# Turning attention tiles two slots later, slope in the activation, and a last step of its own, in a two-layer graph kernel

## The chip, the cores and the metric

The kernel runs on one core of one Trainium2 chip. The time is the device time of one execution in microseconds (us). The engines are TensorE (PE; its weight loads, PEld, overlap its matmuls), VectorE (DVE), ScalarE (ACT), GpSimd (POOL) and SyncE (SP), which only issues DMAs here. TensorE has two clock levels, 1.2 and 2.4 GHz; the profile gives the granted clock as a share of the higher one.

## The reference

For 16 graphs of N = 512 nodes with D = 256 features, two layers run one after the other, all in fp32:

```
# layer 0: 8 heads of 64, attention with the adjacency added
dots = q @ k.T * 64 ** -0.5             # per head, masked
attn = softmax(dots) * 0.33 + 0.33 * adj + 0.33 * exp(-adj)
x1   = layernorm(x + concat(attn @ v) @ W_out + b_out)
# layer 1: three hops over edge weights
Xw   = x1 @ Wv + bv                     # sj, si: two products with Xw
e    = leaky_relu(sj[None, :] + si[:, None], 0.2)
A    = adj * exp(e);  T = A / A.sum(-1)
H    = x1 @ Wk0 + T @ x1 @ Wk1 + T @ T @ x1 @ Wk2 + biases
out  = layernorm(x1 + relu(H))
```

## The kernel before

Large products are done in three matmuls each, on a rounded high part and a low part of both operands (hi times hi, hi times lo, lo times hi). ACT writes the high part (L688), DVE the low part (L875), and only then can PE use the operand. Such tiles are called x_hi and x_lo, k_hi and k_lo and so on.

The program is written out in full, one instruction stream for each engine, with semaphores between them. It goes in **steps**: one ahead of the first graph, one for each of the 16 graphs, and a last one. A step has 32 **slots**. A slot is one unit of layer 0's attention for the step's graph: one head and one of four tiles of 128 query rows (128 by 512 scores). In the same slots layer 1 of the graph before runs as **jobs**, and the first two products of the next graph. Each engine goes through the slots in order and does what is due in them. What is due is fixed by tables of (slot, name, index): `LAYER0_JOBS`, `LAYER1_JOBS` and `NEXT_JOBS` for products on PE, whose result ACT and DVE take a slot later, and `*_SIDE` for the rest. The fraction of a slot number only orders jobs inside a slot.

A unit u goes through this chain:

- `score_pair` on PE (L584), for units u and u + 1 together in every second slot, into two score banks. It waits until `negated_scores` has read both banks for the pair ahead.
- `negated_scores` on DVE in slot u (L844): scaled, masked scores into `probs`, and the row's extreme into `exp_bias`.
- `exponent` on ACT in slot u + 1 (L747), with the row sum.
- `add_edges` on DVE in slot u + 1 (`NORM_LAG`): the reciprocal of the sum (L853) and then probs times reciprocal plus `edge_row` (L857). The reciprocal waits for the exponent of the same unit.
- `turn` on PE in slot u + 2: four transposes of 128 by 128 (L594) that wait for L857 of this unit.
- `take_turned` on ACT in slot u + 3 (L755): copy from PSUM.
- `weigh` on PE (L617), for four units at once, seven slots after the last of them.

`probs` has four buffers. Products go through three PSUM banks (`RING`) in turn.

The edge weights of layer 1, for each of four row tiles: `source_score` on PE; `edge_score` on ACT (L710, adds the column's score); `leaky` on DVE (L914, the larger of the score and 0.2 times it); `alpha_exp` on ACT (L714); the product with the adjacency on POOL (L1033); and the split `alpha_split` into edge_hi (ACT, L721) and edge_lo (POOL, L1027). `diffuse2` multiplies them with hop_hi and hop_lo, which come from `hop12`, and `diffuse1` does it again. At the end of a graph come `moments1` (DVE), the root (POOL, L996, L998) and `normalize1` (ACT, L730, four tiles), then one store (L419).

`edge_row`, the adjacency part of layer 0, is made ahead by ACT (L702), POOL (`edge_sum`, L1022) and DVE (`edge_mask`, L887). POOL's program waits at its top for the bias `b_out`, which only `add_bias` (L1005) reads.

## Time and profile before

| what | value |
|---|---|
| time, median of 3 runs | 1646.32 us (1643.53 to 1646.58) |
| profiled execution | 1640.66 us |
| its span, first to last instruction | 1638.9 us |
| mean granted clock | 0.976 |
| PE busy | 1513.6 us (92%) |
| DVE busy | 1382.1 us (84%) |
| ACT busy | 1088.0 us (66%) |
| POOL busy | 365.4 us (22%) |

The span lies 1.76 us inside the profiled execution, and the execution 5.66 us under the median of the runs. Busy time of PE counts overlapped matmuls once. In a wait, the engine, tile and line on the left stood idle for the event on the right; "issue" means that nothing in the profile shows what it waited for. In lines ahead of a graph's first L844, the start of the program and the first graph are kept apart from the steady graphs, since layer 1 and layer 0 run beside each other only from the second graph on.

### The profile page before, as it was taken

The numbers are of one execution on the slowest core, as the hardware profiler recorded it, in microseconds if no ns is written. First come the engines' busy times: TensorE is split into PE (matmuls) and PEld (weight loads), VectorE is DVE, ScalarE is ACT, GpSimd is POOL, SyncE is SP. The second block draws the span as 40 slices with busy tenths as digits, with TensorE's granted clock in tenths as the row PEclk, the third lists the DMA queues.
The fourth block names the chain that finished last, engine by engine and source line by source line (L and its number), as shares of the span: only waits on it lengthen the run. The fifth ranks groups of instructions, "written<-read, shape, count | busy, mean of one in ns | idle before, by whom it ended". The sixth has DMA issues, their size and how long they took to land.

```text
span 1638.9 us, 29460 instructions
## 1 busy us (share of the span) xinstructions
PE 1513.6 (92%) x10060; PEld 1131.6 (69%) x10060; DVE 1382.1 (84%) x3931; ACT 1088.0 (66%) x2433; POOL 365.4 (22%) x326
## 2 busy tenths in 40 slices
PE   6889999999999999999999999999999999999966
PEld 4557777767776767777767777677777767777755
DVE  5878979798897988979798898988979798897944
ACT  4767667586666767667586666767667577666732
POOL 1012213141131312213141131313113141120302
PEclk9999999999999999999999999999999999999987
DMA  4101010110101102011110102011110110100100
GB/s 143 67 20 54 26 49 27 54 40 27 41 27 54 40 28 59 20 55 27 54 39 27 45 23 67 27 45 43 33 41 27 54 40 27 54 14 27 27 14 13
DMA packets 45156, 65.34 MB, mean 40 GB/s; under 512 B 3536, under 2 KB 23632, under 8 KB 45008
## 3 DMA queue, kind: packets, MB, share of 16 engines
q1 hardware_dynamic: 45008, 63.46, 12.8%
q8 instruction: 82, 1.34, 0.3%
q14 instruction: 66, 0.54, 0.1%
HBM read 55.06 MB, written 8.39 MB: 39 GB/s over the span
## 4 chain that ended last, share of the span: by engine, by line
DVE 37%; issue 34%; PE 24%; ACT 2%; POOL 1%; SPq 1%; DMA 0%; ACTq 0%; DVEq 0%; POOLq 0%
DVE probs L857 8%; PE job_bank L465 5%; PE job_bank L466 5%; PE job_bank L467 5%; PE out_bank L617 4%; DVE x_lo L875 3%; PE score_bank L584 3%; PE turned_bank L594 3%; DVE hop_lo L875 2%; DVE edge L914 2%; DVE row_inv L853 2%; DVE exp_bias L844 2%; DVE hop L943 2%; DVE k_lo L875 2%; DVE y L954 2%
## 5 line engine op out<-in xcount | busy, mean ns | idle before, releaser
L747 ACT ACTIVATE probs<-probs,exp_bias 128x512 f32<-128x512 f32 x512 | 369.8, 722 | 211.2 <-DVE exp_bias L844 211.1
L857 DVE SCALAR_TENSOR_TENSOR probs<-probs,row_inv,edge_row 128x512 f32<-128x512 f32 x512 | 453.2, 885 | 18.2
L844 DVE CUSTOM_DVE_ANT_0 probs<-score_bank,column_bias,row_neg_scale 128x512 f32<-128x512 f32 x512 | 381.7, 746 | 102.2 <-issue 74.1
L755 ACT ACTIVATE turned<-turned_bank 128x512 f32<-128x512 f32 x512 | 303.6, 593 | 181.8 <-PE turned_bank L594 181.8
L594 PE MATMUL turned_bank<-ident,probs 128*128 128x128 f32 x2048 | 297.9, 277 | 35.0 <-DVE probs L857 34.9
L594 PEld LDWEIGHTS turned_bank<-ident,probs 128*128 128x128 f32 x2048 | 236.0, 141 | 94.2 <-DVE probs L857 62.5
L1022 POOL TENSOR_TENSOR edge_row<-edge_row,adj_row 128x512 f32<-128x512 f32 x64 | 83.4, 1304 | 604.5 <-ACT edge_row L702 585.7
L617 PE MATMUL out_bank<-turned,value 128*64 128x256 f32 x1536 | 188.6, 388 | 0.0
L465 PE MATMUL job_bank<-hop_hi,edge_hi 128*128 128x256 f32 (+1 forms) x512 | 153.1, 299 | 18.5 <-DVE hop_lo L875 14.6
L584 PE MATMUL score_bank<-k_hi,q_hi 64*128 64x512 f32 x512 | 128.6, 498 | 35.5 <-DVE k_lo L875 29.8
L467 PE MATMUL job_bank<-hop_hi,edge_lo 128*128 128x256 f32 (+1 forms) x512 | 145.4, 284 | 0.0
L466 PE MATMUL job_bank<-hop_lo,edge_hi 128*128 128x256 f32 (+1 forms) x512 | 145.0, 283 | 0.0
L617 PEld LDWEIGHTS out_bank<-turned,value 128*64 128x64 f32 x1536 | 102.3, 137 | 58.4 <-issue 16.3
L465 PE MATMUL job_bank<-x_hi,wqkv_hi 128*128 128x512 f32 x256 | 118.6, 463 | 16.6 <-DVE wqkv_lo L795 9.4
L465 PEld LDWEIGHTS job_bank<-hop_hi,edge_hi 128*128 128x128 f32 x512 | 97.4, 190 | 44.8 <-issue 27.0
L1033 POOL TENSOR_TENSOR edge<-edge,adj_t 128x512 f32<-128x512 f32 x64 | 88.5, 1393 | 172.4 <-ACT edge L714 172.4
L584 PEld LDWEIGHTS score_bank<-k_hi,q_hi 64*128 64x128 f32 x512 | 48.3, 184 | 110.0 <-issue 62.1
L466 PE MATMUL job_bank<-x_lo,wqkv_hi 128*128 128x512 f32 x256 | 107.0, 418 | 0.0
L467 PE MATMUL job_bank<-x_hi,wqkv_lo 128*128 128x512 f32 x256 | 106.9, 418 | 0.0
L996 POOL TENSOR_TENSOR rstd<-var,neg_half 128x4 f32<-128x4 f32 x32 | 32.5, 1017 | 333.5 <-DVE var L869 333.5
L1027 POOL TENSOR_TENSOR edge_lo<-edge,edge_hi 128x512 fp32r<-128x512 f32 x64 | 96.6, 1519 | 39.6 <-ACT edge_hi L721 39.6
L584 PE MATMUL score_bank<-k_hi,q_lo 64*128 64x512 f32 x512 | 103.4, 398 | 0.0
(125 smaller groups left out, 3144.9 us busy)
## 6 DMA issues: line engine op xcount, KB each, us to landing
adj_row<-in_adj_dram SPq DMA_DIRECT2D x16, 1024.0 KB, 6.4
adj_t<-in_adj_t_dram SPq DMA_DIRECT2D x64, 256.0 KB, 2.7
x_turned<-in_x_t_dram SPq DMA_DIRECT2D x16, 512.0 KB, 4.4
mix<-in_x_dram SPq DMA_DIRECT2D x16, 512.0 KB, 4.0
out_dram<-y SPq DMA_DIRECT2D x16, 512.0 KB, 3.1
adj_t<-in_L_gnn_W_qkv_dram SPq DMA_DIRECT2D x2, 512.0 KB, 5.8
mask_in<-in_nodemask_dram SPq DMA_DIRECT2D x16, 64.0 KB, 3.4
edge<-in_L_gnn_W_qkv_dram SPq DMA_DIRECT2D x1, 512.0 KB, 8.2
```

The costliest lines, as they stand in the source:

```text
L465: nc.tensor.matmul(dst, a_hi, b_hi, start=(n == 0), stop=False)
L466: nc.tensor.matmul(dst, a_hi, b_lo, start=False, stop=False)
L467: last = nc.tensor.matmul(dst, a_lo, b_hi, start=False, stop=(n == len(pairs) - 1))
L584: last = nc.tensor.matmul(score_bank[head][:, :], q[rows, pair % 2, cols], k[rows, pair % 2, :], start=(step == 0), stop=(step == 2))
L594: last = nc.tensor.transpose(turned_bank[u % 2][:, tile(j)], probs[:, u % BUFS, tile(j)], ident[:, :])
L617: last = nc.tensor.matmul(out_bank[head * DH:(head + 1) * DH, cols], weights, turned[:, head, j, cols], start=(j == 0), stop=(j == NT - 1))
L747: nc.scalar.activation(half, half, ACT.Exp, bias=exp_bias[:, u % 2:u % 2 + 1], scale=-1.0, accum_out=row_sum[:, i:i + 1]).then_inc(exp_wri ...
L755: nc.scalar.activation(turned[:, u % 2, :, i * P:(i + 1) * P], turned_bank[u % 2][:, :].rearrange("p (j i) -> p j i", j=NT), ACT.Copy).the ...
L844: nc.vector.tensor_tensor_reduce(out=probs[:, u % BUFS, :], in0=score_bank[u % 2][:, :], in1=column_bias[:, :], scale=row_neg_scale[:, i:i ...
L857: nc.vector.scalar_tensor_tensor(out=probs[:, u % BUFS, :], in0=probs[:, u % BUFS, :], scalar=row_inv[:, i:i + 1], in1=edge_row[:, tile, : ...
L875: nc.vector.tensor_tensor(low, whole(plan, name, index), f32(high), ALU.subtract).then_inc(split_written.sem, 1)
L1027: nc.gpsimd.tensor_tensor(edge_lo[:, index, :], weights, f32(edge_hi[:, index, :]), ALU.subtract).then_inc(edge_split.sem, 1)
```

## The change

Eight things are changed together.

- **Lags.** `TURN_LAG` is new: `turn` runs in slot u + 4 (was u + 2) and `take_turned` in u + 5. `NORM_LAG` is 2: L857 of unit u moves to slot u + 2, and its reciprocal, now `invert_sum`, stays in slot u + 1 and waits there. `probs` gets six buffers. `weigh` stays.
- **Slope.** `leaky` goes; `edge_score` uses ACT's Prelu with the slope 0.2.
- **Tables.** Most numbers of the tables are new. Among them: key 0 of the next graph goes from slot 30 to 29, the edge scores are spread over slots 16 to 19, alpha_split 3 goes from slot 21 to 22, moments1 from 30 to 29.
- **Last step.** It has tables of its own and six banks. The last heads are split and multiplied in halves (`head_half`), `diffuse2` runs with the source tile j outside and the four row tiles inside (`diffuse_rows`), the products with the adjacency go from POOL to DVE, and both normalizations are shared by ACT (tiles 0, 2) and DVE (tiles 1, 3).
- **Last store.** Four stores, one for each tile as it is done, take the place of one.
- **Wait for b_out.** It moves from POOL's top to the first `add_bias`.
- **Idle matmuls.** 36 transposes of the identity at the start of PE, 16 matmuls of 512 columns after `out_product` and 8 after `diffuse2` in the last step. Nobody reads their results.
- **Setup.** The jobs of the first graph that prepare weights are spread otherwise.

```diff
 NEXT_JOBS = [
-    (27.75, "query", 0), (30.5, "key", 0)]
+    (26.75, "query", 0), (29.25, "key", 0)]
 
...
-    (16, "edge_score", 0), (16, "leaky", 0), (16, "edge_score", 1), (16, "edge_score", 2), (16, "alpha_exp", 0),
-    (16, "leaky", 1), (16, "alpha_exp", 1), (17, "edge_score", 3), (17, "leaky", 2), (17, "leaky", 3),
...
+    (16, "edge_score", 0), (16, "alpha_exp", 0), (17, "edge_score", 1), (17, "alpha_exp", 1),
+    (17, "alpha_split", 0), (18, "edge_score", 2), (19, "alpha_exp", 2), (19, "edge_score", 3),
...
+    (21.5, "hop12", 0), (22.75, "hop12", 1), (23.25, "hop12", 2), (23.5, "hop12", 3), (23.75, "diffuse2", 0),
...
-NORM_LAG = 1
+NORM_LAG = 2
+TURN_LAG = 4
+WEIGH_LAG = 7
 RING = 3
+EARLY = 36
+LAST_RING = 6
 X_BIAS_SLOT = 14
+AFTER_OUT = 16
+AFTER_DIFFUSE = 8
...
+        self.ring = LAST_RING if self.last else RING
+        offset = 0 if self.last else self.offset
+        self.bank = {j[1:]: (n + offset) % self.ring for n, j in enumerate(self.jobs)}
...
-    BUFS = 4
-    assert UNITS == len(SLOTS) and UNITS % BUFS == 0 and NT == 4 and KT == 2 and HT == 4 and HOPS == 3 and N == 512
...
-            store_graph(B, B - 1)
-            out_stored.wait(sp, B, 1, 16)
+            rows = out[bass.ds(B - 1, 1)].rearrange("b (t p) d -> p (b t) d", p=P)
+            for t in range(NT):
+                sp.wait_ge(last_rows[t], 1)
+                sp.dma_start(rows[:, t, :], y[:, t, :]).then_inc(last_stored, 16)
...
+            for _ in range(EARLY):
+                nc.tensor.transpose(turned_bank[0][:, 0:P], ident[:, :], ident[:, :])
...
+            def diffuse_pair(dst, i, j, width, stop):
+
+                cols, moving = tile(i), (hop_hi[:, j, 0:width], hop_lo[:, j, 0:width])
+                nc.tensor.matmul(dst, edge_hi[:, j, cols], moving[0], start=(j == 0), stop=False)
+                nc.tensor.matmul(dst, edge_hi[:, j, cols], moving[1], start=False, stop=False)
+                return nc.tensor.matmul(dst, edge_lo[:, j, cols], moving[0], start=False, stop=stop)
+
...
+                if name == "diffuse2":
+                    for j in range(NT):
+                        split_ready(plan, s, "hop12", j)
+                        edge_split.wait(pe, s, j + 1)
+                        for i in range(NT):
+                            last = diffuse_pair(banks[i], i, j, width, j == NT - 1)
+                            if j == NT - 1:
...
+            def keep_clock(count):
+
+                for _ in range(count):
+                    nc.tensor.matmul(turned_bank[0][:, :], wqkv_hi[:, 0, 0, 0:P], wqkv_hi[:, 0, 0, :], start=True, stop=True)
...
+                        diffuse_rows(plan, s, name)
+                        if name == "diffuse2":
+                            keep_clock(AFTER_DIFFUSE)
...
+                if plan.last and (name, index) == ("out_product", 1):
+                    turned_written.wait(pe, s, UNITS, back=1)
+                    keep_clock(AFTER_OUT)
...
-                    last = nc.tensor.transpose(turned_bank[u % 2][:, tile(j)], probs[:, u % BUFS, tile(j)], ident[:, :])
+                    last = nc.tensor.transpose(turned_bank[u % 2][:, tile(j)], unit_probs(s - back, u)[:, tile(j)], ident[:, :])
...
+                        dst = score_bank[0] if plan.last and half == 1 else out_bank
...
-                    if plan.unit(slot, 2):
-                        turn(s, *plan.unit(slot, 2))
+                    if plan.unit(slot, TURN_LAG):
+                        turn(s, *plan.unit(slot, TURN_LAG))
...
+                elif name == "head_half":
+                    half_done.wait(act, s, 2 * (HT - 1) + index + 1, back=1)
...
-                    nc.scalar.activation(edge[:, index, :], bank[plan.bank["source_score", 0]][:, :], ACT.Identity,
-                                         bias=node_scores[:, index, 0:1]).then_inc(edge_score_written.sem, 1)
+                    nc.scalar.activation(edge[:, index, :], bank[plan.bank["source_score", 0]][:, :], ACT.Prelu,
+                                         bias=node_scores[:, index, 0:1], alpha=SLOPE).then_inc(edge_score_written.sem, 1)
                 elif name == "alpha_exp":
-                    leaky_written.wait(act, s, index + 1)
+                    edge_score_written.wait(act, s, index + 1)
...
-                    for t in range(NT):
+                    for t in range(0, NT, 2 if plan.last else 1):
...
-                    if plan.unit(slot, 3):
-                        take_turned(s, *plan.unit(slot, 3))
+                    if plan.unit(slot, TURN_LAG + 1):
+                        take_turned(s, *plan.unit(slot, TURN_LAG + 1))
...
-            def add_edges(s, back, u):
-
-                i, tile = u % NT, row_tile(u)
+            def invert_sum(s, back, u):
+
...
+            def add_edges(s, back, u):
+
...
+                elif name == "normalize1":
+                    if plan.last:
+                        for t in (1, 3):
+                            normalize_rows(s, y, y, rstd1, shift1, shift1_written, t).then_inc(last_rows[t], 1)
+                elif name == "alpha_exp":
+                    if plan.last:
+                        weights = edge[:, index, :]
+                        alpha_exp_written.wait(dve, s, index + 1)
+                        adj_loaded[index].wait(dve, s, 1, 16, back=1)
+                        nc.vector.tensor_tensor(weights, weights, adj_t[:, index, :], ALU.mult
...
-                elif name == "leaky":
-                    scores = edge[:, index, :]
-                    edge_score_written.wait(dve, s, index + 1)
-                    nc.vector.scalar_tensor_tensor(out=scores, in0=scores, scalar=SLOPE, in1=scores,
-                                                   op0=ALU.mult, op1=ALU.max).then_inc(leaky_written.sem, 1)
...
+            def normalize_rows(s, dst, src, rstd, shift, written, t):
+
+                written.wait(dve, s, 1)
+                return nc.vector.tensor_scalar(dst[:, t, :], src[:, t, :], rstd[:, t:t + 1], shift[:, t:t + 1],
+                                               ALU.mult, ALU.add)
...
+                    if plan.unit(slot, 1):
+                        invert_sum(s, *plan.unit(slot, 1))
                     if plan.unit(slot, NORM_LAG):
                         add_edges(s, *plan.unit(slot, NORM_LAG))
...
-            pool.wait_ge(b_out_loaded, 16)
...
+                    if s == 0:
+                        pool.wait_ge(b_out_loaded, 16)
...
-                        elif name == "alpha_exp":
+                        elif name == "alpha_exp" and not plan.last:
```

Three places show how instructions move. First PE between two graphs: L584 are the scores of slot 30 and, three rows from the end, those of the next graph's slot 0; the rows with wqkv are the product key 0, whose k_lo that next score needs; L594 are turns. Before:

```order
L584 MATMUL score_bank<-k_hi,q_hi 128x512 x2
L584 MATMUL score_bank<-k_lo,q_hi 128x512 x2
L584 MATMUL score_bank<-k_hi,q_lo 128x512 x2
L465 MATMUL job_bank<-x_hi,wqkv_hi 128x512
L466 MATMUL job_bank<-x_lo,wqkv_hi 128x512
L467 MATMUL job_bank<-x_hi,wqkv_lo 128x512
L465 MATMUL job_bank<-x_hi,wqkv_hi 128x512
L466 MATMUL job_bank<-x_lo,wqkv_hi 128x512
L467 MATMUL job_bank<-x_hi,wqkv_lo 128x512
L594 MATMUL turned_bank<-ident,probs 128x128 x8
L584 MATMUL score_bank<-k_hi,q_hi 128x512 x2
```

After (scores L684, turns L694):

```order
L684 MATMUL score_bank<-k_hi,q_hi 128x512 x2
L684 MATMUL score_bank<-k_lo,q_hi 128x512 x2
L684 MATMUL score_bank<-k_hi,q_lo 128x512 x2
L694 MATMUL turned_bank<-ident,probs 128x128 x8
L684 MATMUL score_bank<-k_hi,q_hi 128x512 x2
```

The six matmuls of key 0 no longer stand in slot 30; PE has only turns between the scores.

Second DVE in slots 30 and 31, from the scores of unit 31 (before) and of unit 30 (after) on. L844 or L953 are negated scores, L853 and L857 or L962 and L970 are reciprocal and added edges, L875 or L988 the low parts. Before:

```order
L844 ISA probs,exp_bias<-score_bank,column_bias,row_neg_scale 128x512
L844 ISA exp_bias 128x1
L875 TENSOR_TENSOR k_lo<-job_bank,k_hi 128x512
L853 RECIPROCAL row_inv<-row_sum 128x1
L857 SCALAR_TENSOR_TENSOR probs<-probs,row_inv,edge_row 128x512
L887 SCALAR_TENSOR_TENSOR edge_row<-edge_row,mask_col,mask_in 128x512 x2
L827 TENSOR_SCALAR column_bias<-mask_in 128x512
L833 TENSOR_SCALAR row_neg_scale<-mask_col 128x4
```

After:

```order
L953 ISA probs,exp_bias<-score_bank,column_bias,row_neg_scale 128x512
L953 ISA exp_bias 128x1
L988 TENSOR_TENSOR k_lo<-job_bank,k_hi 128x512
L962 RECIPROCAL row_inv<-row_sum 128x1
L970 SCALAR_TENSOR_TENSOR probs<-probs,row_inv,edge_row 128x512
L988 TENSOR_TENSOR head_lo<-out_bank,head_hi 128x512
L951 MEMSET wait_carrier 128x1
L953 ISA probs,exp_bias<-score_bank,column_bias,row_neg_scale 128x512
L953 ISA exp_bias 128x1
L962 RECIPROCAL row_inv<-row_sum 128x1
L970 SCALAR_TENSOR_TENSOR probs<-probs,row_inv,edge_row 128x512
L1000 SCALAR_TENSOR_TENSOR edge_row<-edge_row,mask_col,mask_in 128x512 x2
```

k_lo stands behind the negated scores of unit 31 before, and behind those of unit 30 after, with the added edges, the low part of the heads and the negated scores of unit 31 behind it.

Third PE in the last step in `diffuse2`, with the numbers of the banks. Before, the last source tile of row tile 0 and the first of row tile 1:

```order
L465 MATMUL job_bank2<-hop_hi,edge_hi 128x258
L466 MATMUL job_bank2<-hop_lo,edge_hi 128x258
L467 MATMUL job_bank2<-hop_hi,edge_lo 128x258
L465 MATMUL job_bank0<-hop_hi,edge_hi 128x258
L466 MATMUL job_bank0<-hop_lo,edge_hi 128x258
L467 MATMUL job_bank0<-hop_hi,edge_lo 128x258
```

After, the first source tile for all four row tiles:

```order
L555 MATMUL job_bank1<-hop_hi,edge_hi 128x258
L556 MATMUL job_bank1<-hop_lo,edge_hi 128x258
L557 MATMUL job_bank1<-hop_hi,edge_lo 128x258
L555 MATMUL job_bank2<-hop_hi,edge_hi 128x258
L556 MATMUL job_bank2<-hop_lo,edge_hi 128x258
L557 MATMUL job_bank2<-hop_hi,edge_lo 128x258
L555 MATMUL score_bank0<-hop_hi,edge_hi 128x258
L556 MATMUL score_bank0<-hop_lo,edge_hi 128x258
L557 MATMUL score_bank0<-hop_hi,edge_lo 128x258
L555 MATMUL score_bank1<-hop_hi,edge_hi 128x258
L556 MATMUL score_bank1<-hop_lo,edge_hi 128x258
L557 MATMUL score_bank1<-hop_hi,edge_lo 128x258
```

Before, all twelve matmuls of a row tile follow each other in one bank, and the fourth source tile is needed by the tenth of them; after, the four row tiles take turns for each source tile, in four banks.

## Rows read from the trace of the kernel before

**Rows 1.** Busy time by stage; columns in the first row
```profile
core 0: us, PE busy (x) PEld busy (x) DVE busy (x) ACT busy (x) POOL busy (x), PEclk, DMA share, GB/s
...
24.40:104.80 80.40, 65.93 (x392) 43.54 (x393) 66.05 (x191) 54.18 (x126) 9.44 (x8) 0.94 0.12 41
...
201.80:1477.70 1275.90, 1213.37 (x8166) 910.17 (x8165) 1117.15 (x3173) 876.98 (x1965) 296.95 (x260) 0.99 0.13 39
...
1568.90:1638.90 70.00, 42.27 (x244) 34.95 (x244) 24.68 (x74) 20.40 (x42) 14.26 (x14) 0.79 0.04 16
```

**Rows 2.** Waits in the 13 steady graphs: us in total, times, longest
```profile
PEld turned_bank L594 <- DVE probs L857: 36.1, 60, 0.8
...
PE score_bank L584 <- DVE k_lo L875: 23.7, 13, 2.1
...
PE job_bank L465 <- DVE hop_lo L875: 18.3, 26, 0.9
...
PE turned_bank L594 <- DVE probs L857: 16.7, 57, 0.4
...
PEld score_bank L584 <- DVE exp_bias L844: 8.4, 26, 0.4
```

**Rows 3.** Waits in the stretch of the first graph
```profile
DVE probs L844 <- issue: 9.9, 9, 3.7
PE turned_bank L594 <- DVE probs L857: 9.8, 10, 1.8
...
PE score_bank L584 <- DVE exp_bias L844: 3.6, 3, 2.4
```

**Rows 4.** Groups by line over the span: busy us, mean ns | idle before
```profile
L857 DVE SCALAR_TENSOR_TENSOR probs<-probs,row_inv,edge_row 128x512 f32<-128x512 f32 x512 | 453.2, 885 | 18.2
...
L914 DVE SCALAR_TENSOR_TENSOR edge<-edge 128x512 f32<-128x512 f32 x64 | 49.3, 811 | 2.4 <-ACT edge L710 2.4
...
L710 ACT ACTIVATE edge<-job_bank,node_scores 128x512 f32<-128x512 f32 x64 | 40.3, 683 | 7.0 <-PE job_bank L554 7.0
```

**Rows 5.** Start in order of time: start us, us, then [idle before <-releaser]
```profile
0.78 1.28 ACT L688 ACT_TABLE_LOAD   x1 [0.78 <-PEq L1058]
...
16.93 0.68 DVE L875 TENSOR_TENSOR k_lo<-job_bank,k_hi 128x512 fp32r<-128x512 f32 x1
...
20.11 2.51 POOL L1022 TENSOR_TENSOR edge_row<-edge_row,adj_row 128x512 f32<-128x512 f32 x2 [18.76 <-DMA b_out_all<-in_L_gnn_b_out_dram]
...
21.42 2.42 DVE L887 SCALAR_TENSOR_TENSOR edge_row<-edge_row,mask_col,mask_in 128x512 f32<-128x512 f32 x2 [3.81 <-POOL edge_row L1022]
...
24.42 0.75 DVE L844 CUSTOM_DVE_ANT_0 probs<-score_bank,column_bias,row_neg_scale 128x512 f32<-128x512 f32 x1
```

**Rows 6.** Seam between two graphs, in order of time
```profile
783.69 0.50 PE L584 MATMUL score_bank<-k_hi,q_hi 64*128 64x512 f32 x2
...
784.58 0.50 PE L465 MATMUL job_bank<-x_hi,wqkv_hi 128*128 128x512 f32 x1
...
788.60 0.69 DVE L875 TENSOR_TENSOR k_lo<-job_bank,k_hi 128x512 fp32r<-128x512 f32 x1
...
789.34 0.50 PE L584 MATMUL score_bank<-k_hi,q_hi 64*128 64x512 f32 x2 [1.79 <-DVE k_lo L875]
```

**Rows 7.** After the last scores, in order of time
```profile
1570.65 2.07 ACT L730 ACTIVATE y<-y,shift,rstd 128x256 f32<-128x256 f32 x4 [1.82 <-POOL shift L998]
...
1592.86 2.71 PE L510 MATMUL job_bank<-ident,x 128*128 128x128 f32 x8 [4.88 <-ACT x L725]
```

**Rows 8.** End, in order of time
```profile
1616.19 0.56 PE L465 MATMUL job_bank<-hop_hi,edge_hi 128*128 128x258 f32 x1 [0.25 <-POOL edge_lo L1027]
...
1633.61 2.07 ACT L730 ACTIVATE y<-y,shift,rstd 128x256 f32<-128x256 f32 x4 [9.56 <-POOL shift L998]
```

**Rows 9.** Busy time in two stretches of the end; columns as Rows 1
```profile
1588.00:1604.00 16.00, 9.78 (x41) 8.10 (x42) 6.05 (x23) 4.07 (x8) 1.21 (x2) 0.68 0.01 2
1604.00:1616.50 12.50, 7.92 (x31) 5.61 (x30) 4.24 (x8) 8.07 (x19) 10.40 (x8) 0.84 0.00 0
```

More of the change, by code:

```diff
@@ L347, in graph_layers @@
         out_written = layer1_only("out_written", 1)
+        last_rows = [sem(f"last_rows{t}") for t in range(NT)]
         out_stored = every("out_stored", 1)
@@ L483, in begin @@
             def begin(plan, s, name, index):
-                n = plan.order[name, index] - RING
-                if n >= 0:
+                n = plan.order[name, index] - plan.ring
+                if plan.last and n < 0:
+                    if n == -LAST_RING:
+                        for j in plan.previous.jobs[-RING:]:
+                            signal, back, count = bank_read(plan.previous, *j[1:])
+                            if signal is split_written:
+                                signal.wait(pe, s, count - len(plan.previous.split))
+                            else:
+                                signal.wait(pe, s, count, back=1 + back)
+                        exp_bias_written.wait(pe, s, UNITS, back=1)
+                    elif n == -1:
+                        turned_written.wait(pe, s, UNITS, back=1)
+                elif n >= 0:
                     signal, back, count = bank_read(plan, *plan.jobs[n][1:])
@@ L610, in weigh @@
                 turned_written.wait(pe, s, 2 * NT * pair + NT * half + NT, back=back)
+                if plan.last and half == 1:
+                    exp_bias_written.wait(pe, s, UNITS, back=1)
                 cols = slice(half * 2 * P, (half + 1) * 2 * P)
```

117 lines of the change are left out of this document (85 added, 32 removed), and 14 rows, old and new, of tables (LAST_JOBS, LAYER1_JOBS).

## The prediction

> **What bounds the kernel now.** I read busy time by stage first [rows 1]. The 13 steady graphs take 1275.90 / 13 = 98.15 us each, and PE is busy for 1213.37 / 13 = 93.3 of that, DVE for 85.9, ACT for 67.5, POOL for 22.8. So PE is the bound in four fifths of the time, and it idles 4.8 us a graph. In the first graph, which has no layer 1 beside it, PE and DVE are both busy for only 66 of 80.4 us: there they wait for each other. After the last scores PE works 42.27 of 70.00 us, at a granted clock of 0.79: a chain through all engines.
>
> Next the waits. In the steady graphs three releasers explain PE's idle time [rows 2]: turns for the added edges, 16.7 / 13 = 1.3 us a graph by PE and 36.1 / 13 = 2.8 by the weight load that must come first; the first score for k_lo, 23.7 / 13 = 1.8; products for hop_lo, 18.3 / 13 = 1.4. Scores for exp_bias add 8.4 / 13 = 0.65 by the weight load. In the first graph turns wait 9.8 us for the added edges, and DVE in turn 9.9 us ahead of negated scores, with 3.6 us of scores waiting for exp_bias between them [rows 3]: a circle of three engines. Last I read start and end in order of time [rows 5, 7, 8].
>
> **The change, part by part.** All sums are against the profiled execution, 1640.66 us, which lies 5.66 under the median of the runs; I add that at the end.
>
> **A, start: -4.6 (bounds -2.0 and -4.6).** POOL's first edge_sum starts at 20.11 us after idling 18.76 for b_out; DVE's edge_mask idles 3.81 for it, and the first negated scores start at 24.42, though k_lo is done at 16.93 + 0.68 = 17.61 [rows 5]. With the wait gone from POOL's top, edge_sum runs as soon as adjacency and exponential are there. DVE then needs after 17.61 two masks, by the like form of L914 at 0.81 each [rows 4], and the 0.58 us between the end of the masks (23.84) and 24.42: 17.61 + 1.62 + 0.58 = 19.81. If the exponential itself is late behind k_hi on ACT, less is won; -2.0 is about half, which I keep as the near bound. The 36 transposes at the start lie where PE has no operand yet, so I cost them at nothing; if they ran into the first product, the price would be a fraction of the 2.71 us that eight transposes take at their slowest [rows 7].
>
> **B, first graph: -10 (bounds -5 and -13).** A turn in slot u + 4 waits for an edge addition that was due two slots earlier on DVE. Of the 9.8 us of waiting turns I take all, and DVE's 9.9 us shrink with them, since they are the same circle. 80.4 - 10 = 70.4 is then 4.4 above the busy time of either engine. The floor is those 66 plus about 1.4, so -13; if added edges, now behind the next negated scores, take back half, it is -5. The six buffers cover the two slots of added life, so negated scores meet no new wait: they needed the turn of u - 4 in slot u - 2, and need the turn of u - 6 in slot u - 2.
>
> **C, graphs 1 to 15: -2.0 each, -30 (bounds 0 and -4.4 each).**
> - Turns: -2.0, midway between 1.3 and 2.8 [rows 2]. What is late next is `take_turned`, in slot u + 5, and `weigh` in u + 7 leaves it two slots.
> - The 64 leaky operations at 811 ns [rows 4] leave DVE: 4 x 0.81 = 3.2 us a graph, all in slots 16 and 17. DVE is no bound (85.9 of 98.15), so only waits behind them count: hop_lo is earlier, of whose 1.4 us I take 0.6 in query 3, 0.4 ahead of diffuse2. Exp_bias gives 0.5 of 0.65.
> - Prelu on ACT for Identity: I cost it at the same 683 ns [rows 4]; a bound from the dearer forms on the page of like size, 0.89 us for L857 on DVE, would add 0.2 x 4 = 0.8 us a graph on an engine that is 67.5 of 98.15 busy.
> - The seam between graphs: +0.9. Before, PE had the score of slot 30, key 0's six matmuls and eight turns between two scores; now key 0 is a slot earlier and PE has score and turns alone. In the order of DVE the negated scores of both units of the last pair, added edges, k_lo and head_lo stand behind that score, and the next score waits for unit 31's. Negated scores at 0.75 [rows 5], low parts at 0.69 [rows 6] and added edges at 0.89 [rows 4] make 0.75 + 0.69 + 0.89 + 0.69 + 0.75 = 3.8. With the score of 784.58 - 783.69 = 0.89 ahead [rows 6] that is 4.7, against 0.89 and eight turns of work on PE (an estimate of 0.9, a third of the 2.71 that eight transposes took with their waits [rows 7]). That leaves a wait of 2.9 where it is 1.8 to 2.0 now, for k_lo [rows 2, 6].
> - Edge score 3, now in slot 19, holds its bank two slots longer, and key 3 needs a bank in slot 20: +0.6. Split 3 of the weights in slot 22 stands next to diffuse2 0 in slot 22; hop_lo waits go as far as 0.9 each [rows 2], so this is between 0 and +1.8; I leave it inside the bound.
> - -2.0 - 0.6 - 0.4 - 0.5 + 0.9 + 0.6 = -2.0. The best case takes turns, hop_lo and exp_bias whole (2.8 + 1.4 + 0.65) and half the seam: -4.4. The worst swaps waits for waits: 0.
>
> **D, end: -12.4 (bounds -6 and -15).**
> - The exponent of unit 31 stands behind a normalization that starts at 1570.65, after 1.82 of waiting for POOL, and takes 2.07 [rows 7]. With moments a slot earlier that is done in time: -2.0.
> - From 1588 to 1604 PE's clock is 0.68 and PE is busy 9.78 us [rows 9]; at full clock this would be 9.78 x 0.68 = 6.7, so at most -3.1 by the idle matmuls: I take -2.7. Shared rows of the first normalization and statistics half as late: -1.7, of the 4.88 that transposes wait for x [rows 7].
> - From 1604 to 1616.5 POOL is busy 10.40 us [rows 9] with four products and four edge_lo, and diffuse2 goes on waiting for it up to 1616.19 [rows 8]. DVE does the products, and POOL keeps about half: -5.2 at most. With the rows of diffuse2 inside, less work stands behind the last split, but PE also starts later: -4.3.
> - The last normalization, 2.07 us from 1633.61 to the store [rows 8], is halved, and four stores of a quarter start earlier: -1.0 and -0.7.
> - Halves of the last heads: nothing; their work is as long, and the ±3 us stay in the bound. Sum -12.4.
>
> The idle matmuls pay nothing if the engine's clock is granted anyway. The sum: -4.6 - 10 - 30 - 12.4 = -57.0, so 1583.7 for a profiled execution, and **1589** us beside the median.
>
> **Rivals.**
> - *Waits only swap* (C is 0): what speaks for it is that PE is busy 93.3 of 98.15 [rows 1] and that each wait taken lets the next releaser through; against it, DVE has 12 us a graph to spare. 1646.3 - 27.0 = 1619.
> - *Better*: C is -4.4 each, 1646.3 - 27.0 - 66 = 1553. For it, PE would then be idle under 1 us; against, the seam.
> - *Slower*: edge weights queue on ACT. Four edge scores and exponentials now lie between exponents in slots 16 to 20, and the third split, in slot 22, is what diffuse2 needs in the same slot. If diffuse2 stands 3 us a graph behind edge_lo 3, C is +45 and the time 1664. It decides from 27.0 / 15 = 1.8 us a graph on. Against it, POOL idles three quarters of the time and PE starts with three other splits.
> - *Table loads*: if Prelu and the exponential don't share one table, ACT loads at each switch. One load took 1.28 us [rows 5]; with eight switches a graph this is 10.2 us on ACT, which idles 30. I price it at half, 5 us a graph, on the path: 1646.3 - 27.0 + 75 = 1694. Against it, the order of the changed program has one load, as before. The Trainium skill, "ScalarE activation tables: per-element evaluation and per-set limits", section "What a function is on this engine", says that two functions of different sets are one load (1283 ns) apart, and that with the same operands an instruction costs the same whichever table it reads; the trace agrees on the load, with 1.28 us, and has no Prelu.
> - *Idle matmuls don't hold the clock*: D loses 2.7 and the time is 1592.
>
> **How the numbers follow.** Chances: forecast 0.46, swap 0.30, better 0.14, slower 0.06 (a third of it near its turning point, within 0.2%), table loads 0.01, idle matmuls without effect 0.03. The range goes from 1556 (4.2 a graph in C, 63 us, with the other 27) to 1627 (C nothing, A and B at their near bounds: 2 + 5 + 12.4); it leaves out the better half of "better" and the slower cases. A difference of 0.2%, 3.3 us, is about what a measurement of this kernel can tell. Faster 0.93, same 0.02, slower 0.05.
>
> **What would show it.** In the profile after: first negated scores near 19.8 us (A); the first graph near 70 us with no wait of turns for added edges over 1 us in all (B); about 96.2 us from graph to graph, no row of turns waiting for added edges near the top, and the score's wait at the seam longer, behind exp_bias (C); under 58 us after the last scores, with the clock of the stretch after out_product above 0.9 (D). The prediction is wrong if the steady graphs stay at 98 us, or if a wait for edge_lo or exp_bias of over 1.8 us a graph stands where the turns' was.

## The result and the profile after

The changed kernel takes 1590.18 us (median of 4, 1589.63 to 1591.06) where the kernel before took 1644.92 beside it (median of 4, 1639.89 to 1646.58): a ratio of 0.9673, interval 0.965 to 0.9696. The forecast was 1589. Its profiled execution took 1591.06 us with a span of 1589.3, against 1638.9 before. So the two traces are 49.6 us apart, and the medians 54.7: before's traced execution was one of its quicker ones. Of one run below, e3_lags_slope, two of four executions were slow ones (3562.75 and 1614.95 us), and its figure is of the two others.

Busy time by stage answers to [rows 1] (same columns; a stage again begins with a graph's first negated scores):

```profile
21.10:92.80 71.70, 63.25 (x393) 43.74 (x393) 63.22 (x190) 53.18 (x124) 9.77 (x8) 0.95 0.13 46
...
187.80:1439.10 1251.30, 1201.76 (x8167) 920.17 (x8167) 1036.95 (x3120) 876.03 (x1965) 308.63 (x260) 0.98 0.13 40
...
1527.80:1589.30 61.50, 42.66 (x276) 34.96 (x276) 26.96 (x79) 19.99 (x43) 7.62 (x8) 0.91 0.05 18
```

Start 24.4 to 21.1, first graph 80.4 to 71.7, steady graphs 98.15 to 1251.3 / 13 = 96.25, end 70.0 to 61.5. DVE lost 1117.15 - 1036.95 = 80.2 us over the 13 graphs, 6.2 each; the leaky operations are 3.2 of these, and with the lags alone (e1 below) it loses 4.5.

The waits of the steady graphs answer to [rows 2]:

```profile
PE score_bank L684 <- DVE exp_bias L953: 41.8, 26, 2.6
PEld score_bank L684 <- DVE head_lo L988: 36.1, 13, 2.8
...
PEld job_bank L501 <- DVE hop_lo L988: 8.0, 13, 0.6
PE job_bank L501 <- POOL edge_lo L1159: 5.7, 13, 0.5
```

Turns wait for added edges no more, and the wait for hop_lo is down to 8.0 / 13 = 0.6 us a graph. In their place the score waits for exp_bias, 41.8 / 13 = 3.2 us a graph. Of its 26 waits 13 are of 0.65 us, near slot 20, and 13 are of 2.57, between two graphs, at the seam. In order of time there, as [rows 6]:

```profile
759.45 0.69 DVE L988 TENSOR_TENSOR k_lo<-job_bank,k_hi 128x512 fp32r<-128x512 f32 x1
...
761.43 0.74 DVE L953 CUSTOM_DVE_ANT_0 probs<-score_bank,column_bias,row_neg_scale 128x512 f32<-128x512 f32 x1
...
762.33 0.80 PE L684 MATMUL score_bank<-k_hi,q_hi 64*128 64x512 f32 x2 [2.57 <-DVE exp_bias L953]
...
764.50 0.63 PE L502 MATMUL job_bank<-x_lo,wqkv_hi 128*128 128x512 f32 x1
```

k_lo is done at 760.14, 2.2 us ahead of the score, but the negated scores of unit 31 only come after an edge addition and head_lo. What follows the wait is slow: a matmul of 512 columns takes 0.63 us, where it takes 0.40 when the clock is at 1.00 (0.39 and 0.40 in the seams of e9 and e11 below). The granted clock of these three stretches shows it (columns as before):

```profile
760.00:763.00 3.00, 0.67 (x4) 0.63 (x6) 3.00 (x10) 2.29 (x6) 1.98 (x3) 0.83 0.00 0
763.00:766.00 3.00, 3.00 (x11) 1.96 (x8) 2.92 (x9) 3.00 (x8) 0.05 (x1) 0.50 0.30 109
766.00:769.00 3.00, 3.00 (x10) 2.39 (x10) 1.83 (x6) 1.77 (x4) 1.43 (x1) 0.53 0.74 241
```

After PE's long idle stretch the engine runs at its lower level, 1.2 GHz, for over 5 us.

The start answers to [rows 5]:

```profile
15.02 4.07 POOL L1154 TENSOR_TENSOR edge_row<-edge_row,adj_row 128x512 f32<-128x512 f32 x3 [13.66 <-ACT edge_row L808]
...
15.49 1.07 DVE L910 TENSOR_TENSOR bk_sum<-mix 128x256 f32<-128x256 f32 x1 [1.85 <-DMA mix<-in_L_gnn_bk_dram]
16.60 1.37 DVE L912 TENSOR_TENSOR bk_sum<-bk_sum,mix 128x256 f32<-128x256 f32 x1
...
18.49 0.67 DVE L988 TENSOR_TENSOR k_lo<-job_bank,k_hi 128x512 fp32r<-128x512 f32 x1
...
21.07 0.75 DVE L953 CUSTOM_DVE_ANT_0 probs<-score_bank,column_bias,row_neg_scale 128x512 f32<-128x512 f32 x1
```

The edge sums start 5 us earlier, and k_lo comes 1.56 us later than before: two small sums ahead of it on DVE, which the prediction had not named, now take 1.07 and 1.37 us beside POOL.

The end answers to [rows 7]:

```profile
1528.34 2.06 ACT L836 ACTIVATE y<-y,shift,rstd 128x256 f32<-128x256 f32 x4
...
1530.30 0.71 ACT L856 ACTIVATE probs<-probs,exp_bias 128x512 f32<-128x512 f32 x1
...
1532.74 3.68 PE L720 MATMUL out_bank<-turned,last_value 128*64 128x256 f32 x16
...
1536.47 0.38 ACT L794 ACTIVATE hop_hi<-out_bank 128x256 fp32r<-128x256 f32 x1 [4.89 <-PE out_bank L720]
...
1541.44 1.95 PE L720 MATMUL score_bank<-turned,last_value 128*64 128x256 f32 x16
```

The normalization no longer waits, but it still stands ahead of the exponent of unit 31. The first half of the last heads is weighed at the slow clock (3.68 us, the second half 1.95), and ACT sits 4.89 us at head_half with the last turned tiles queued behind it.

### The profile page after: what moved, and what is told of

It reads as the page before. It is cut to its first block, busy times and chain, and to the rows that moved or that the text cites. A ratio compares the mean times of both kernels' runs of the same rounds, so it can differ in the third digit from the quotient of the medians.

```text
span 1589.3 us, 29525 instructions
## 1 busy us (share of the span) xinstructions
PE 1496.4 (94%) x10120; PEld 1143.9 (72%) x10120; DVE 1291.2 (81%) x3876; ACT 1084.9 (68%) x2430; POOL 373.2 (23%) x322
## 4 chain that ended last, share of the span: by engine, by line
PE 44%; DVE 28%; issue 22%; ACT 4%; POOL 1%; DMA 1%; SPq 0%; DVEq 0%; ACTq 0%; POOLq 0%
DVE probs L970 12%; PE job_bank L501 10%; PE job_bank L502 8%; PE job_bank L503 8%; PE score_bank L684 6%; PE out_bank L720 6%; PE turned_bank L694 5%; DVE x_lo L988 2%; DVE exp_bias L953 1%; DVE row_inv L962 1%; DVE head_lo L988 1%; DVE y L1053 1%; DVE k_lo L988 1%; POOL edge_lo L1159 1%; DVE stats L1034 1%
## 5 line engine op out<-in xcount | busy, mean ns | idle before, releaser
L953 DVE CUSTOM_DVE_ANT_0 probs<-score_bank,column_bias,row_neg_scale 128x512 f32<-128x512 f32 x512 | 381.6, 745 | 146.2 <-issue 145.5
L970 DVE SCALAR_TENSOR_TENSOR probs<-probs,row_inv,edge_row 128x512 f32<-128x512 f32 x512 | 437.0, 853 | 0.0
L694 PE MATMUL turned_bank<-ident,probs 128*128 128x128 f32 x2048 | 288.5, 277 | 5.4 <-ACT turned L864 5.4
L694 PEld LDWEIGHTS turned_bank<-ident,probs 128*128 128x128 f32 x2048 | 238.8, 142 | 55.1 <-issue 31.7
L1154 POOL TENSOR_TENSOR edge_row<-edge_row,adj_row 128x512 f32<-128x512 f32 x64 | 91.7, 1434 | 505.8 <-ACT edge_row L808 505.8
L684 PE MATMUL score_bank<-k_hi,q_hi 64*128 64x512 f32 x512 | 130.3, 504 | 58.2 <-DVE exp_bias L953 53.0
L501 PE MATMUL job_bank<-hop_hi,edge_hi 128*128 128x258 f32 (+1 forms) x480 | 142.6, 297 | 6.1 <-POOL edge_lo L1159 6.1
L684 PEld LDWEIGHTS score_bank<-k_hi,q_hi 64*128 64x128 f32 x512 | 48.9, 186 | 131.2 <-issue 64.6
L503 PE MATMUL job_bank<-hop_hi,edge_lo 128*128 128x258 f32 (+1 forms) x480 | 135.7, 283 | 0.0
L502 PE MATMUL job_bank<-hop_lo,edge_hi 128*128 128x258 f32 (+1 forms) x480 | 135.3, 282 | 0.0
L1126 POOL TENSOR_TENSOR rstd<-var,neg_half 128x4 f32<-128x4 f32 x32 | 38.9, 1215 | 381.0 <-DVE var L982 381.0
L501 PEld LDWEIGHTS job_bank<-hop_hi,edge_hi 128*128 128x128 f32 x480 | 90.5, 189 | 30.7 <-issue 21.9
L684 PE MATMUL score_bank<-k_hi,q_lo 64*128 64x512 f32 x512 | 104.7, 401 | 0.0
L684 PE MATMUL score_bank<-k_lo,q_hi 64*128 64x512 f32 x512 | 104.4, 401 | 0.0
```

The costliest lines, as they stand in the source:

```text
L501: nc.tensor.matmul(dst, a_hi, b_hi, start=(n == 0), stop=False)
L502: nc.tensor.matmul(dst, a_hi, b_lo, start=False, stop=False)
L503: last = nc.tensor.matmul(dst, a_lo, b_hi, start=False, stop=(n == len(pairs) - 1))
L684: last = nc.tensor.matmul(score_bank[head][:, :], q[rows, pair % 2, cols], k[rows, pair % 2, :], start=(step == 0), stop=(step == 2))
L694: last = nc.tensor.transpose(turned_bank[u % 2][:, tile(j)], unit_probs(s - back, u)[:, tile(j)], ident[:, :])
L953: nc.vector.tensor_tensor_reduce(out=unit_probs(s, u), in0=score_bank[u % 2][:, :], in1=column_bias[:, :], scale=row_neg_scale[:, i:i + 1] ...
```

## Experiments

Each ratio is to runs of the kernel before on the same chip; its medians there lie between 1644.38 and 1647.32 us, so between runs ratios compare better than times. A graph's time is the steady stretch of the run's trace by 13. It is of one execution, and executions of one kernel differ, by up to 11.5 us in e1, which is 0.8 a graph.

| run | us | ratio to before, interval | us a steady graph |
|---|---|---|---|
| before | 1644.92 | 1 | 98.15 |
| changed | 1590.18 | 0.9673, 0.965 to 0.9696 | 96.25 |
| e1_lags | 1598.16 | 0.9702, 0.9661 to 0.9743 | 95.51 |
| e2_slope | 1609.40 | 0.9778, 0.9742 to 0.9815 | 95.60 |
| e3_lags_slope | 1578 to 1580 | 0.9594, 0.9549 to 0.964 | 94.35 |
| e4_old_lags | 1640.92 | 0.9976, 0.9959 to 0.9992 | 98.96 |
| e5_no_idle | 1593.22 | 0.969, 0.9667 to 0.9714 | 96.26 |
| e6_old_tables | 1566.49 | 0.9519, 0.9484 to 0.9555 | 94.23 |
| e7_key0_back | 1570.62 | 0.9548, 0.9531 to 0.9564 | 94.80 |
| e8_start_end | 1588.44 | 0.9656, 0.9633 to 0.968 | 96.28 |
| e9_seam_idle | 1577.85 | 0.9584, 0.9558 to 0.961 | 95.24 |
| e10_best | 1559.82 | 0.9477, 0.9453 to 0.9502 | 94.35 |
| e11_best_idle | 1551.30 | 0.9432, 0.9407 to 0.9457 | 93.50 |
| e12_wait_top | 1593.91 | 0.969, 0.9669 to 0.9711 | 96.14 |

The steady stretches of e2, e3, e6, e9, e10 and e11, in this order (columns as before; the third figure from the end is the granted clock):

```profile
207.50:1450.30 1242.80, 1195.66 (x8166) 902.73 (x8165) 1068.40 (x3120) 871.30 (x1965) 294.85 (x260) 1.00 0.14 40
191.80:1418.40 1226.60, 1188.26 (x8167) 909.98 (x8166) 1031.50 (x3121) 874.22 (x1964) 297.80 (x260) 0.99 0.14 41
190.30:1415.30 1225.00, 1186.60 (x8166) 908.94 (x8165) 1031.71 (x3120) 874.00 (x1964) 297.40 (x260) 0.99 0.14 41
188.50:1426.60 1238.10, 1210.78 (x8296) 926.25 (x8295) 1037.94 (x3120) 872.69 (x1965) 309.53 (x260) 1.00 0.14 40
185.90:1412.40 1226.50, 1186.82 (x8169) 909.12 (x8168) 1032.71 (x3121) 874.51 (x1964) 297.09 (x260) 0.99 0.14 41
185.00:1400.50 1215.50, 1197.06 (x8243) 916.48 (x8243) 1030.83 (x3120) 874.08 (x1964) 299.32 (x260) 1.00 0.14 41
```

**e1_lags, e2_slope, e3_lags_slope, e4_old_lags: which part carries the steady graphs.** The theory was that the lags do; the rivals were slope and tables. In e1 the lags, `invert_sum` and the six buffers go into the kernel before; in e2 the slope; in e3 both. e4 is the changed kernel with

```diff
-NORM_LAG = 2
-TURN_LAG = 4
+NORM_LAG = 1
+TURN_LAG = 2
```

> The kernel before with the lags alone: turns in slot u + 4, added edges in u + 2, the reciprocal in u + 1, six buffers; old tables, slope on VectorE, old last step. Theory (the lags carry the steady gain, by the turns' 1.3 to 2.8 us a graph): about 96.6 us a graph against 98.15 in the 13 steady graphs, the first graph 71 to 72 against 80.4, the time about 1615. Rival 1 (the slope's 3.2 us on VectorE carry it) and rival 2 (the tables carry it): the first graph shrinks as said, but the steady graphs stay above 97.8, the time about 1635.

> The kernel before with the slope in ScalarE's Prelu alone; lags, tables (but for the four leaky entries) and last step are old. Theory: VectorE is no bound, so only the waits for hop_lo shrink: 97.3 to 97.8 us a graph against 98.15, the first graph unchanged, the time 1635 to 1640. Rival 1 (the slope carries the steady gain): 96.4 to 96.8 a graph, the time about 1622. Rival 2 (tables): 98.1, the time about 1643. If Prelu needs table loads beside the exponential, they show as instructions of 1.28 us and the time is above before's.

> The kernel before with lags and slope, without the new tables, the last step, the idle matmuls or the moved wait for b_out. Theory: lags and slope together make the steady gain, 96.0 to 96.5 us a graph, the first graph 71 to 72, the time about 1608 to 1612. Rival 2 (the tables carry it): 97.3 or more a graph, the time above 1622.

> The changed kernel with turns back in slot u + 2 and added edges in u + 1; slope, tables, last step, idle matmuls and wait as changed. Theory: turns wait for added edges again by 1.3 to 2.8 us a graph, so 97.6 to 98.5 us against the changed kernel's 96.25, the first graph back near 80, the time 1618 to 1632. Rivals 1 and 2: 96.3 to 96.8 a graph, the time about 1600 (the first graph alone).

Lags alone give -2.64 us a graph, slope alone -2.55, both -3.80: each theory was half of it, and the times lie under what was expected, by 17 us in e1 and by 26 or more in e2 and e3. The two parts are not cleanly apart: before, e1 and e3 ran their steady graphs at a clock of 0.99 and e2 at 1.00, so some of the slope's 2.55 may be clock. No table load appears but the one at the start. The surprise is e3: with old tables, old start and old end it is quicker than the changed kernel by 11 us, so the new tables cost 96.25 - 94.35 = 1.9 us a graph. With the old lags (e4) they cost more: a graph takes 98.96, 3.4 more than e2 (at clocks of 0.98 and 1.00), and more than the 97.6 to 98.5 expected. Turns stand first in its waits (us in total, times, longest):

```profile
PE turned_bank L694 <- DVE probs L970: 61.4, 57, 1.7
```

**e6_old_tables and e7_key0_back: what in the tables costs.** e6 has the six steady tables of before; e7 only

```diff
-    (26.75, "query", 0), (29.25, "key", 0)]
+    (27.75, "query", 0), (30.5, "key", 0)]
```

> The changed kernel with the six steady tables of before (without the leaky entries); lags, slope, last step, idle matmuls, first graph's setup and the moved wait stay. Theory (the new tables cost, by the seam between graphs): 94.2 to 94.6 us a graph instead of 96.25, the ends as in the changed kernel, the time about 1565. Rival (tables pay where the last step and setup are as changed): 96 or more a graph, the time 1587 or more.

> The changed kernel with two numbers back: query 0 in slot 27 and key 0 in slot 30, as before. Theory (the seam is the loss): the first score waits for k_lo again, 1.9 us instead of 2.7 for the negated scores of unit 31, and TensorE's clock does not fall behind it in most graphs, so 94.4 to 95.2 us a graph and a time of 1566 to 1577. Rival (the loss lies in the edge scores that are spread over slots 16 to 19, with the score of slot 20 waiting 0.8): 95.9 or more a graph, the time 1585 or more.

e6 takes 94.23 a graph, e7 94.80, both as their theories had it: two of the 72 numbers, 46 of which are new, win back 1.45 of 2.0 us a graph. But four of the six tables serve the first graph too, and in e6 it takes 74.5 us instead of 71.7, and the end 64.2 instead of 61.5, where the stretch up to the end of out_product is 22.3 us long instead of 19.6. So at the two ends together the new tables gain 5.5 us, about what they cost in three steady graphs. In e7 the seam's wait is that for k_lo again, 23.2 / 13 = 1.8 us a graph:

```profile
PE score_bank L684 <- DVE k_lo L988: 23.2, 13, 1.8
PE score_bank L684 <- DVE exp_bias L953: 8.4, 13, 0.7
```

**e9_seam_idle: wait or clock.** The changed kernel, with idle matmuls at the end of slot 31:

```diff
+                    if slot == SLOTS[-1] and plan in (SECOND, FULL):
+                        following = FULL if s + 1 < B - 1 else FINAL
+                        idle = begin(following, s + 1, *following.jobs[0][1:])
+                        for _ in range(SEAM_IDLE):
+                            nc.tensor.matmul(idle[:, :], wqkv_hi[:, 0, 0, 0:P], wqkv_hi[:, 0, 0, :], start=True, stop=True)
```

> The changed kernel with ten idle matmuls of 512 columns at the end of slot 31 of each graph but the first and the last, into the bank that the next graph's first product will use; nothing reads them. They fill the 2.7 us in which the first score waits for the negated scores of unit 31. Theory (of the seam's loss the greater part is the clock that falls behind the wait): the wait of 2.7 us stays, filled; the matmuls behind it run at the full clock, and a graph takes 94.7 to 95.3 us instead of 96.25: 1569 to 1577. Rival (the loss is the wait alone): 96.0 to 96.5 a graph, 1587 to 1592.

In order of time at a seam:

```profile
754.76 2.55 PE L740 MATMUL job_bank<-wqkv_hi 128*128 128x512 f32 x10
757.60 0.50 PE L685 MATMUL score_bank<-k_hi,q_hi 64*128 64x512 f32 x2 [0.29 <-DVE exp_bias L959]
...
758.83 0.39 PE L503 MATMUL job_bank<-x_lo,wqkv_hi 128*128 128x512 f32 x1
```

The score waits as long, behind useless work, and the matmuls after it take 0.39 instead of 0.63. A graph takes 95.24, at the edge of what was expected, and the time falls by 12.3 us: the clock behind the seam costs the changed kernel 1.0 us a graph. But that is not most of what sets it apart from the old tables. The same lines save 0.85 a graph there too (e10 to e11, below; by the medians 8.5 us in all, about 0.6 a graph), and with the clock at 1.00 in both the new tables still cost 95.24 - 93.50 = 1.74. So the theory falls as well as the rival: both tables lose to the clock, and the new ones lose to waits besides. The seam's is longer: here ten idle matmuls and a wait take 2.55 + 0.29, in e11 six and a wait 1.64 + 0.23, 0.97 less. Another shows only now that the clock doesn't cover it, in e9's waits:

```profile
PE turned_bank L695 <- ACT turned L870: 7.4, 13, 0.7
```

Turns wait 7.4 / 13 = 0.6 us a graph for a copy on ACT, and e11 has no such row. These make 1.5 of the 1.74.

**e5_no_idle: the idle matmuls at both ends.** `EARLY`, `AFTER_OUT` and `AFTER_DIFFUSE` are 0.

> The changed kernel without any idle matmuls (no transposes at the start, none after out_product or diffuse2). Theory (they hold the clock where PE waits on other engines): the steady graphs are unchanged at 96.2 us; at the start the first products run at 0.63 us a matmul instead of 0.40, but k_lo stands behind the sums of biases on VectorE, so the first negated scores move by under 0.5 us; at the end the stretch from out_product to diffuse2 falls to a clock of about 0.7 and the end grows by 2.5 to 4 us. The time is 1592 to 1595. Rival (the idle matmuls do nothing for the clock): the same time and the same clock, within 0.5 us.

The end takes 63.0 us instead of 61.5: the idle matmuls there are worth 1.5, less than expected. The whole of it lies between out_product and the first edge score; from the end of diffuse2 on both take 17.7 us, so the 8 behind diffuse2 gain nothing. The times can't show so little: their intervals overlap. In the stretch behind out_product the granted clock is 0.77 without them, and 1.00 with them:

```profile
1543.00:1558.00 15.00, 9.41 (x56) 8.38 (x55) 6.57 (x24) 2.29 (x5) 1.21 (x2) 0.77 0.00 1
```
```profile
1545.00:1560.00 15.00, 12.71 (x80) 10.61 (x79) 6.71 (x24) 3.42 (x7) 1.21 (x2) 1.00 0.00 0
```

Sixteen idle matmuls don't always hold the clock: of the nine runs that have them it fell behind them in e4 and e7, where the stretch from out_product to the first edge score takes 12.6 us, against 11.3 in the seven others and 12.8 in e5.

At the start the first six products take 0.63 us a matmul without the transposes and 0.40 with them, yet the first negated scores come at 20.7 without and 21.07 with: they stand behind DVE, not PE. All nine runs with the transposes show 0.40 there, and all five without them 0.63, so here transposes alone were enough for the full clock. It need not last: the next six products, from 12.4 us on, take 0.63 in e4, e9 and e12.

**e12_wait_top: the moved wait by itself.** One line back at the top of POOL's program:

```diff
             pool.wait_ge(constants, 3)
+            pool.wait_ge(b_out_loaded, 16)
```

> The changed kernel with GpSimd's wait for b_out back at the top of its program. Theory (the moved wait pays 3.3 us and not 4.6, since GpSimd's edge sums now run beside the sums of biases on VectorE and stretch them from 0.42 to over 1 us each): with the wait back the two sums take 0.42 and 0.43 us again, k_lo ends near 17.5 instead of 19.2, and the first negated scores start near 24.3 instead of 21.07; the time is 1592 to 1594. Rival (the sums are long for another reason, such as their transfer): they stay over 1 us with GpSimd idle.

```profile
15.34 0.42 DVE L910 TENSOR_TENSOR bk_sum<-mix 128x256 f32<-128x256 f32 x1 [1.53 <-DMA mix<-in_L_gnn_bk_dram]
15.79 0.42 DVE L912 TENSOR_TENSOR bk_sum<-bk_sum,mix 128x256 f32<-128x256 f32 x1
...
20.69 4.16 POOL L1153 TENSOR_TENSOR edge_row<-edge_row,adj_row 128x512 f32<-128x512 f32 x3 [19.33 <-DMA b_out_all<-in_L_gnn_b_out_dram]
21.99 3.40 DVE L1000 SCALAR_TENSOR_TENSOR edge_row<-edge_row,mask_col,mask_in 128x512 f32<-128x512 f32 x2 [4.57 <-POOL edge_row L1153]
...
25.97 0.75 DVE L953 CUSTOM_DVE_ANT_0 probs<-score_bank,column_bias,row_neg_scale 128x512 f32<-128x512 f32 x1
```

With POOL idle the sums take 0.42 each; now it is the masks that lie beside POOL's edge sums, and they are long, 1.70 each, against 0.70 each in the changed kernel (1.40 for two). The start is 25.97, not 24.3: the new tables put a third edge sum right behind the first two, and the masks fall beside it. So the moved wait is worth 4.9 us at the start of the changed kernel, and 1.5 of that pays for the new order. The whole time differs by 3.7, as expected.

**e8_start_end: mends at the ends.** The sums of biases go into slot 3 of the first graph; the rest in short:

```diff
-    (5, "out_product", 0), (8.5,
+    (6.5, "out_product", 0), (8.5,
...
-    (0, "head_half", 0), (4, "head_half", 1),
+    (4, "head_half", 0), (6, "head_half", 1),
...
+                    if plan.last and slot == 3:
+                        job(FINAL, s - 1, "normalize1", 0)
```

> The changed kernel with two mends at the ends. Start: the two sums of biases on VectorE go from ahead of q_lo and k_lo into slot 3 of the first graph. End: the normalization of graph 14 goes behind the exponent of unit 31, the first half of the last heads is split in slot 4 and its product follows the second weighing, and ten idle matmuls stand between the turns. Theory: first negated scores at 19.5 instead of 21.07, and the stretch from the last negated scores to the end of out_product 15 to 16 us instead of 19.4, together 4 to 5.5 us: 1585 to 1586. Rival (other waits end there): under 2 us, 1588 or more.

Beside these lines, ten idle matmuls stand between the turns. The end is 59.2 us, 2.3 shorter, but the start only 0.5, and the time 1.7: about the rival's (two of its four executions took 1586 us, two 1590).

```profile
16.54 3.46 DVE L1012 SCALAR_TENSOR_TENSOR edge_row<-edge_row,mask_col,mask_in 128x512 f32<-128x512 f32 x2 [0.25 <-POOL edge_row L1168]
...
1529.37 1.95 PE L721 MATMUL out_bank<-turned,last_value 128*64 128x256 f32 x16
...
1532.43 2.06 ACT L842 ACTIVATE y<-y,shift,rstd 128x256 f32<-128x256 f32 x4
```

At the start k_lo is 2.9 us earlier, and the masks then stand beside POOL's sums and take 3.46. At the end the weighing runs at the full clock, but the normalization now stands ahead of the last turned tile.

**e10_best and e11_best_idle: a better version.** e10 joins old steady tables, the first graph's new ones with key 0 back, e8, and masks behind the first negated scores. e11 adds the lines of e9 with six idle matmuls.

> What the runs point to: the changed kernel with the steady tables of before, the first graph's new tables with key 0 in slot 30, the mends at the ends, and the first graph's edge masks moved behind its negated scores. Theory: 94.2 us a graph as with the old tables, the first graph near 71, first negated scores near 17.5 us, the end 3 to 5 us shorter than the changed kernel's: 1554 to 1560. Rival (each start or end mended returns as a wait in the first graph, or the end's as another): 1563 to 1567, as with the old tables alone.

> The kernel e10_best with six idle matmuls in the seam of each graph but the first and the last, while the first score waits 1.9 us for k_lo. Theory (the clock at the seam is what makes graphs differ between 93.5 and 96): all steady graphs within 0.3 us of 93.5, 8 to 12 us less than e10_best. Rival (idle matmuls lengthen the seam, or the spread has another cause): the same time as e10_best or up to 5 us more.

e10 lands at 1559.82, at the slow end of what was expected: its first negated scores come at 18.8, since two more small operations of DVE now lie beside POOL (0.41 to 0.80 us, 0.17 to 1.13). Its end takes 62.3, and not 3 to 5 less than 61.5: up to the end of out_product it is 20.4 us where e8 has 17.2, so the old steady tables cost about as much there as in e6. Its traced execution, 1563.95, was one of its longer ones. In e11 each steady graph takes 93.5 us, and the time is 1551.30, 39 us less than the changed kernel:

```profile
741.54 1.64 PE L761 MATMUL job_bank<-wqkv_hi 128*128 128x512 f32 x6
...
743.41 0.51 PE L706 MATMUL score_bank<-k_hi,q_hi 64*128 64x512 f32 x2 [0.23 <-DVE k_lo L1026]
...
744.66 0.40 PE L524 MATMUL job_bank<-x_lo,wqkv_hi 128*128 128x512 f32 x1
```

## Why the prediction was right, and where only its sum was

- **The sum** was -57.0 between profiled executions and measured -49.6. I then added 5.66 for the medians; the changed kernel's median is 0.88 under its own traced execution. The two errors, 7.4 too much saved and 6.5 too much added, leave the forecast 0.9 us from the time, 1.2 after rounding to 1589. By its steps the forecast was good to half a per cent; that it agrees to a thousandth is chance.
- **A, -4.6, measured -3.35** (24.42 to 21.07). The mechanism held. What the step missed is that POOL, once free, slows the operations of DVE that it now lies beside (e12), and that two sums stood ahead of k_lo. That the transposes cost nothing held; they also gain nothing (e5).
- **B, -10, measured -8.7**. Turns wait no more, and the mechanism held; that the lags take the whole of it did not. With the old lags in the changed kernel (e4, first row) the first graph takes 78.2 us and turns wait 11.3 of them for added edges again, which is 6.5 more. With the old tables (e6, second row) it takes 74.5, 2.8 more; the prediction had the tables at nothing here. All these are single executions, and the clock moves them: the slope has no work in the first graph, which has no layer 1, yet e1 and e3 differ there, 77.1 and 73.7 us at clocks of 0.91 and 0.95, and so do before and e2, 80.4 and 84.6 at 0.94 and 0.87.

```profile
21.40:99.60 78.20, 66.04 (x401) 44.19 (x402) 67.57 (x192) 54.25 (x126) 8.97 (x8) 0.96 0.12 43
20.80:95.30 74.50, 63.58 (x393) 43.18 (x393) 63.31 (x191) 53.44 (x124) 9.04 (x8) 0.96 0.14 45
```

- **C, -2.0 a graph, measured -1.9** (-29.1 for 15 graphs, of a forecast -30). The terms were too small on both sides: lags and slope together give -3.8 where I had 3.5 in four terms, the slope alone -2.55 where I had gone by the waits behind DVE (0.6 + 0.4 + 0.5), and the tables cost 1.9 where I had 1.5. The seam's wait is 2.57 where 2.9 was forecast. What was wrong in kind is the price of a wait on PE by its length alone: the lower clock behind the seam costs 1.0 a graph (e9), and 0.85 with the old tables (e11). In the sum it changes little, since both tables pay it. Before was not run with filled seams, so that its 98.15 holds such a part too is likely but not shown. The 0.6 for key 3's bank did not show; turns that wait for a copy on ACT are 0.6 instead.
- **Prelu** takes 686 ns as against 683 before [rows 4], and the program loads one table. By the Trainium skill, "ScalarE activation tables: per-element evaluation and per-set limits", section "What a function is on this engine", with the same operands the cost doesn't depend on the table; the trace agrees to 3 ns.
- **D, -12.4, measured -8.5.** From the last negated scores to the end of out_product it is +0.6 where I had -2.0: the exponent still stands behind the normalization, and head_half stops ACT for 4.89 us; e8 gets 2.3 back. From there to the first edge score it is -3.9 of a forecast -4.4: 1.5 by the idle matmuls, where I had 2.7 (e5), and 2.4 by the shared rows and the rest, where I had 1.7. The edge weights give 4.0 of 4.3: 6.4 up to the end of diffuse2, of which 2.3 come back behind it. The last normalization and store give 1.1 of 1.7. But for e5 and e8 no run takes the end apart; these are differences of two traces. The rows are the operation right behind out_product (mix), the first edge score, the last matmul of diffuse2 and the last normalization, in the first block before (its normalization is in [rows 8]), in the second the changed kernel:

```profile
1588.02 0.69 DVE L920 TENSOR_TENSOR mix<-job_bank,mix 128x512 f32<-128x512 f32 x1 [2.14 <-PE job_bank L467]
...
1603.20 1.84 ACT L710 ACTIVATE edge<-job_bank,node_scores 128x512 f32<-128x512 f32 x3 [7.00 <-PE job_bank L554]
...
1622.20 0.28 PE L467 MATMUL job_bank<-hop_hi,edge_lo 128*128 128x258 f32 x1
```
```profile
1547.47 0.69 DVE L1043 TENSOR_TENSOR mix<-job_bank,mix 128x512 f32<-128x512 f32 x1 [1.80 <-PE job_bank L503]
...
1558.75 1.84 ACT L816 ACTIVATE edge<-job_bank,node_scores 128x512 f32<-128x512 f32 x3 [5.01 <-PE job_bank L651]
...
1571.39 0.28 PE L557 MATMUL score_bank<-hop_hi,edge_lo 128*128 128x258 f32 x1
...
1585.12 1.09 ACT L836 ACTIVATE y<-y,shift,rstd 128x256 f32<-128x256 f32 x2 [9.20 <-POOL shift L1128]
```

- **Rivals.** "Better" (-4.4 a graph) was nearest to what the kernel could do: -3.8 with the old tables, and -4.65 in e11. "Slower" fell: edge_lo holds diffuse2 for 5.7 / 13 = 0.4 us a graph. "Waits only swap" fell as a whole, though the tables do swap half of what lags and slope gain. "Table loads" fell with the one load, and "idle matmuls don't hold the clock" with 0.77 against 1.00 (e5).
- **Its signs.** The first graph, the steady graphs, the turns and the clock behind out_product came as said; the first negated scores at 21.07 instead of 19.8 and the end of 61.5 instead of under 58 did not. One sign of being wrong came true as it is worded: a wait for exp_bias of over 1.8 us a graph, here 3.2. It can't be held against the forecast, which itself has 2.9 of it at the seam and counts it in its sum, but as a sign it was badly drawn.

What stays open is where the last 0.2 us a graph of the tables' 1.74 lie, how much of the slope's gain is clock, and why, behind the same wait of 1.8 us for k_lo, the clock falls in some graphs and not in others (in e2, with that wait in every graph, it stays at 1.00).

## What to carry to other kernels

When a change joins new lags with new tables, time the parts apart: a good sum can hide a part that costs half of what the others gain. Price a stall of TensorE by its length and by the matmuls that run at the lower clock behind it, and fill a stall that can't be moved with matmuls that nobody reads, which is also how to see what else waits there. Before an engine is set free earlier, look at what the engines beside it do in that stretch.
